# A pre-norm transformer layer on 8 cores: diagonal and full attention pairs in turn, projection groups over three quarters of a head, later weight loads and scale rows

**Profiler page.** The page is one execution under the profiler, slowest core; times in us unless marked ns, Lnnn a source line. Parts: engine busy times, 40 slices in busy tenths (PEclk is TensorE's granted clock), DMA queues, the critical chain, the costliest instruction groups (busy, mean ns, idle before and its releaser), DMA issues.

```text
span 5139.6 us, 61039 instructions; the slowest of 8 cores (5116.5 to 5139.6 us)
## 1 busy us (share of the span) xinstructions
PE 4864.1 (95%) x22702; PEld 2212.0 (43%) x23078; DVE 2932.9 (57%) x3535; ACT 1726.6 (34%) x2348; POOL 174.0 (3%) x304
## 2 busy tenths in 40 slices
PE   6989999999688999998999999999999999999999
PEld 3434434443333444444444444444444444444444
DVE  4545677777666545546646565677887864224120
ACT  3421356665555676673133333111111110000000
POOL 0000000000000000000000000000000000000000
PEclk9999999999899999999999999999999999999999
DMA  6757767678654333444677776578778736566543
GB/s 162 171 126 202 181 187 190 186 195 212 161 143 119 135 134 132 160 147 129 170 230 233 213 225 194 180 200 208 220 210 205 217 139 208 176 199 213 169 148 103
DMA packets 461816, 916.43 MB, mean 178 GB/s; under 512 B 134738, under 2 KB 243284, under 8 KB 424532
## 3 DMA queue, kind: packets, MB, share of 16 engines
q1 hardware_dynamic: 363332, 625.11, 42.5%
q0 software_dynamic: 70800, 211.86, 15.1%
q10 hardware_dynamic: 27392, 75.51, 5.2%
HBM read 767.67 MB, written 169.87 MB: 182 GB/s over the span
## 4 chain that ended last, share of the span: by engine, by line
PE 82%; DVE 10%; DMA 3%; ACT 2%; issue 2%; POOL 0%; ACTq 0%; DVEq 0%; SPq 0%; another core or an unknown queue 0%; POOLq 0%
PE big L84 39%; PE pb L84 21%; PE p2b L84 18%; DVE p_rinv L84 4%; PE p1b L84 4%; DVE p_cw L84 1%; DMA p_W<-WvT 1%; DVE p_lnS L84 1%; DVE att L84 1%; DMA p_R<-wuT 1%; ACT p_rinv L84 1%; DMA att<-vd 1%; DVE p_x L84 1%; ACT att L84 1%; DVE p_xr L84 1%
## 5 line engine op out<-in xcount | busy, mean ns | idle before, releaser
L84 PE MATMUL big<-p_xiT,p_wg 128*128 128x512 bf16 x4013 | 921.4, 380 | 4.4
L84 ACT ACTIVATE att<-big,g_negB 128x1024 bf16<-128x1024 f32 (+3 forms) x640 | 630.6, 985 | 314.3 <-PE big L84 305.5
L84 PEld LDWEIGHTS big<-p_xiT,p_wg 128*128 128x128 fp8e4 x4096 | 401.5, 98 | 482.9 <-issue 2.7
L84 PE MATMUL pb<-p_xiT,p_wg 128*128 128x512 bf16 x2008 | 460.0, 379 | 4.8 <-DVE p_hm L84 2.7
L84 PE MATMUL p2b<-p_xiT,p_wg 128*128 128x512 bf16 x2006 | 460.0, 379 | 4.4 <-DVE p_Cg L84 2.2
L84 ACT ACTIVATE p_ab<-p_hb 128x512 f32<-128x512 f32 x256 | 161.4, 630 | 782.1 <-DVE p_hb L84 782.1
L84 PE MATMUL pb<-att 128*128 128x512 bf16 (+3 forms) x1261 | 344.5, 354 | 35.1 <-DVE att L84 33.8
L84 PE MATMUL big<-att 128*128 128x512 bf16 (+3 forms) x1250 | 342.7, 355 | 27.8 <-DMA att<-vd 18.6
L84 PE MATMUL p2b<-att,g_onesb 128*128 128x512 bf16 (+3 forms) x1259 | 343.9, 354 | 11.2 <-ACT p_rinv L84 8.6
L84 ACT ACTIVATE p_sg<-p_tg 128x512 f32<-128x512 f32 x256 | 161.1, 629 | 549.7 <-DVE p_tg L84 549.7
L84 DVE TENSOR_SCALAR p_wp<-p_wf,p4a_tau 128x2048 bf16<-128x2048 f32 x184 | 236.6, 1286 | 179.8 <-DMA p_wf<-wgT 144.3
(11 more groups left out here) (220 smaller groups left out, 5906.3 us busy)
## 6 DMA issues: line engine op xcount, KB each, us to landing
p_R<-wgT SPq DMA_DIRECT2D x128, 512.0 KB, 4.5
p_R<-wuT SPq DMA_DIRECT2D x128, 512.0 KB, 4.6
p_wm<-wdT POOLq DMA_DIRECT2D x64, 1024.0 KB, 7.8
hd<-p_hb SPq DMA_DIRECT2D x256, 256.0 KB, 5.8
p_wf<-wdT SPq DMA_DIRECT2D x64, 1024.0 KB, 6.1
p_wf<-hd POOLq DMA_DIRECT2D x64, 1024.0 KB, 8.9
p_wg<-wdtd SPq DMA_DIRECT2D x128, 512.0 KB, 5.1
p_wf<-wgT SPq DMA_DIRECT2D x60, 1024.0 KB, 12.0
```

Source lines behind the costliest of these rows:

```text
L84: real = getattr(eng, meth)(*a, **k)
```

**Old kernel.**

| | before |
|---|---|
| times of 3 runs | 5138.81, 5708.78, 5764.25 us (median 5708.78) |
| profiled execution: its own time, and its span | 5141.18 us, 5139.6 us |
| span of the 8 cores | 5116.5 to 5139.6 us |
| TensorE (PE) busy | 4864.1 us (95%) |
| VectorE (DVE) busy | 2932.9 us (57%) |
| ScalarE (ACT) busy | 1726.6 us (34%) |
| mean granted TensorE clock, core 2 | 0.984 |

**Task.**

```python
# x: (4, 4096, 2048) f32; 16 heads of 128; d_ffn 8192
x = x + attn(_layernorm(x), Wq, bq, Wk, bk, Wv, bv, Wo, bo)
x = x + ffn(_layernorm(x), w_gate, w_up, w_down)

def attn(x, ...):
    q, k, v = (split(x @ W.T + b) for W, b in ((Wq, bq), (Wk, bk), (Wv, bv)))
    q, k = _apply_rope(q, cos, sin), _apply_rope(k, cos, sin)
    scores = jnp.einsum('bhqd,bhkd->bhqk', q, k) / jnp.sqrt(128.)
    scores = jnp.where(causal[None, None], scores, -1e30)
    out = jnp.einsum('bhqk,bhkd->bhqd', jax.nn.softmax(scores, axis=-1), v)
    return out.transpose(0, 2, 1, 3).reshape(b, s, D_MODEL) @ Wo.T + bo

def _weight_quant(w):            # one scale for the whole matrix, ternary
    scale = jnp.clip(jnp.mean(jnp.abs(w)), EPS, None)
    return jnp.clip(jnp.round(w / scale), -1.0, 1.0) * scale
def _act_quant(x):               # one scale for each row, 8 bits
    scale = 127.0 / jnp.clip(jnp.max(jnp.abs(x), axis=-1, keepdims=True), EPS, None)
    return jnp.clip(jnp.round(x * scale), -128.0, 127.0) / scale
def _bitlinear(x, w):
    return jnp.einsum('...i,oi->...o', _act_quant(x), _weight_quant(w))
def ffn(x, w_gate, w_up, w_down):
    return _bitlinear(_silu(_bitlinear(x, w_gate)) * _bitlinear(x, w_up), w_down)
```

**Patch.** Five edits. (1) The diagonal pairs of a head take turns with the first four full pairs, where they came first. (2) In group 1 the projection groups begin at head 4, with two in heads 6, 9, 12 and 15, where heads 1 to 14 had one and head 15 two; groups 2 and 3 keep one a head and two at the end. (3) The fill rate is such that a head's groups are through in three quarters of its steps: 3 (or 6) matmuls a step for 2 in group 1, 2 for 2 in group 2, 2 for 1 in group 3. (4) The 16 loads of the output weights come every sixth step up to step 95, where they came every fourth up to step 63. (5) Rows of scales are multiplied a unit or two later than they were, in the last stripe with the quantisation of h one unit later, and the last of them two column blocks later in the down projection.

```diff
--- before.py
+++ after.py
@@ -843,7 +843,8 @@
 
         def pairs_of(t):
             diag = [(8 * t + j, 8 * t + 4 + j, j * 128) for j in range(4)]
-            return diag + [(2 * i, 2 * i + 1, None) for i in range(4 * t)]
+            full = [(2 * i, 2 * i + 1, None) for i in range(4 * t)]
+            return [p for i in range(4) for p in (diag[i:i + 1] + full[i:i + 1])] + full[4:]
 
         scfree = [(sS, 0), (sS, 0)]
         Efree = [None] * NEB
@@ -981,6 +982,14 @@
         pend = {0: xr_load(0), 1: xr_load(1)}
 
         fillq = []
+        ngrp = [0]
+
+        def groups_at(t, h):
+
+            if t == 1:
+                return 0 if h < 4 else 1 + (h % 3 == 0)
+            return 0 if h == 0 else 1 + (h == NH - 1)
+
         steps = []
         for n, (t, h) in enumerate(heads):
             pl = pairs_of(t)
@@ -1071,12 +1080,12 @@
                 if t == NW_OWN - 1 and 1 <= h <= 8 and i % 8 in (0, 4, 6):
                     tern0(2 * (h - 1) + i // 8, (0, 4, 6).index(i % 8))
                 kt = kv_of(n)[0]
-                if t > 0 and h > 0 and i == 0:
-                    fillq.extend(wo_group(t - 1, h - 1, 0))
-                    if h == NH - 1:
-                        fillq.extend(wo_group(t - 1, 15, 0))
+                if i == 0 and t > 0:
+                    for _ in range(groups_at(t, h)):
+                        fillq.extend(wo_group(t - 1, ngrp[0] % 16, 0))
+                        ngrp[0] += 1
                 if i == 0:
-                    fillrate = -(-len(fillq) // np_)
+                    fillrate = -(-4 * len(fillq) // (3 * np_))
                 bank = big[g % 2]
                 wait(T, scfree[g % 2])
                 if i == 0:
@@ -1110,7 +1119,7 @@
                 consume(g - LAG)
             if epi:
                 epilogue()
-            if g < 64 and g % 4 == 3:
+            if g < 96 and g % 6 == 5:
                 wait(G, (sS, sS.v))
                 wo_load(1)
             if g in (8, 16):
@@ -1475,7 +1484,7 @@
                             bk = 4 + i % 4
                             if u >= 5 and u % 4 == 1:
                                 dtok, bankfree[bk] = h_max(u // 4 - 1, bk, bankfree[bk])
-                            if u >= 6 and u % 4 == 2:
+                            if u >= 7 and u % 4 == 3:
                                 bankfree[bk] = h_row(u // 4 - 1, bk, dtok, bankfree[bk])
                             if u == 3:
                                 wait(G, (sV, sV.v))
@@ -1493,11 +1502,11 @@
                             if w3 == 0:
                                 xi_load(3)
                                 dtok = gate_cols(3)
-                            elif w3 == 1:
+                            elif w3 == 3:
                                 row_mm(4 + i % 4, dtok, bankfree[4 + i % 4])
                                 gate_row(3, 4 + i % 4)
                                 bankfree[4 + i % 4] = (sV, sV.v)
-                            w3 = w3 + 1 if w3 < 1 else None
+                            w3 = w3 + 1 if w3 < 3 else None
                         if i == 110:
                             mean_down(4 + i % 4, bankfree[4 + i % 4])
                             bankfree[4 + i % 4] = (sV, sV.v)
@@ -1545,8 +1554,8 @@
                         sS.inc(Sc.activation(abb[e][:], h[:], AF.Abs))
                         htoks.setdefault((w, fw), []).append((hs, hs.v))
                         hfree[i % 3] = [(hs, hs.v), (sS, sS.v)]
-                        if fw == NFW - 1 and u >= 7:
-                            q_do(last15[(u - 7) // 4])
+                        if fw == NFW - 1 and u >= 8:
+                            q_do(last15[(u - 8) // 4])
                             q_load()
                         if fw == NFW - 1 and u % 4 == 3:
                             last15.append(utok)
@@ -1570,7 +1579,7 @@
             ofree = [None] * 4
             bfree = bankfree
             wait(Sc, *x1free[0], *x1free[1], *[(s, s.v) for s in x1sem])
-            for g in range(9, 16):
+            for g in range(8, 16):
                 q_do(last15[g // 4])
                 q_load()
             kw = 0
@@ -1613,6 +1622,7 @@
                         downdone[w] = (sT, done)
                     if w == 0 and dmc == 0:
                         dtok, bfree[4] = h_max(3, 4, bfree[4])
+                    if w == 0 and dmc == 2:
                         bfree[5] = h_row(3, 5, dtok, bfree[5])
                     if w < NW_OWN - 1:
                         for _ in range(2):
```

**Outcome.** Change in run time: -0.89%.

| | before | after |
|---|---|---|
| lowest time of a run, us | 5135.75 | 5091.73 |
| profiled execution: its own time, its span, us | 5141.18, 5139.6 | 5092.92, 5091.4 |
| ratio to the kernel before | 1 | 0.9911, 95% interval 0.9882 to 0.994 |
| span of the 8 cores, us | 5116.5 to 5139.6 | 5067.0 to 5091.4 |
| PE, DVE, ACT busy, us | 4864.1, 2932.9, 1726.6 | 4868.4, 2935.4, 1727.1 |

The engines do the same work as before, in less time.

What follows compares the result with a forecast made beforehand. TensorE was taken to bound the kernel, so only its idle or low-clock time could be won. The terms 9 + 14 + 4 + 9 + 14 - 6 - 4 gave 40 us off 5139: 5099 us, range 5075 to 5127.

Steps and rivals of the forecast that it cites:

- the order: Attention: context matmuls' waits on masks shrink, 9 us off, mostly group 3; layer norm pieces ahead of masks cost 4 us.
- the fill: Group 1 of attention: most projection waits for the one bank fall, 14 us off, plus 4 us of low clock.
- the loads: Group 0: moving 5 of 16 weight loads to group 1 wins 9 us; the last part's late issue costs 6 us.
- the rows: Behind attention: TensorE's waits of 12.3 and 12.0 us for diagonal matrices mostly hidden a unit later, 14 us off.
- The way to the other side: VectorE pieces over 2 us between diagonal steps hold up masks in most heads of groups 1 to 3: 5155 us.

**Why the prediction was right, and where it was not.**

The prediction was 5099 us, 40 us less, and about 45 us less were measured (ratio 0.9911, 0.9882 to 0.994). Outcome and size were right, but the sum held by luck: of its terms the order was forecast at 5 us and gave 41, the fill at 18 and gave 6, the loads at 3 and gave nothing, the rows at 14 and cost 6. The main cause of the gain is the new order of the pairs: put alone into the kernel before, it gave a ratio of 0.9921 (0.9898 to 0.9943), about 41 us. On top of it all other edits together are worth 1 us by the medians of the cores (5081.7 and 5080.8 us) and 5 us by the ratios, both within the spread of chips and intervals, since they win and lose about the same. Without the new order they are worth 19 us (5107.2 for 5126.0 us): the order and the fill in good part win the same time, and only one of them gets it.

**The order of the pairs, forecast at 9 us and 4 back.** This was the mis-sized step: the order is worth 41 us. The prediction saw only the waits for masks, which fell by 16 us (33.8 to 17.9) with the order alone, most in group 3 as forecast. It missed that the order also decides when the pieces of layer norm reach VectorE, and feared them as a cost. With the order alone and no change to the fill, the waits of the projection matmuls for the residual sum, whose evacuation frees their one bank, fell by 17 us (39.7 to 22.7). In one place of group 1, read in both timelines, one of two reductions of layer norm, 2.3 us each, had moved ahead of the reciprocal, where both had stood right before that evacuation, and the wait was 2.0 us for 4.8. That this is so at every such wait, and how the 41 us divide between masks and residual sum, was not tried apart.

**The fill over three quarters of a head, forecast at 14 us and 4 of low clock in group 1.** The waits for the residual sum fell as forecast, from 39.7 to 12.0 us over attention, though 17 us of that go with the order alone. The time did not follow: with the new order and the old loads in both, group 1 took 225.0 us with the new fill and 223.6 with the old, groups 1 to 3 together 875.0 and 876.3 us, and the part behind attention was 5 us shorter: 6 us in all, for the 18 forecast. The step that failed was to take a vanished wait for time won. TensorE now waits three times in group 1, some 4 us each, for exponentials; in the kernel before it seems to have had projection matmuls to do while ScalarE was held up. That these three are ScalarE standing for layer norm's variance on VectorE (13.3 us in three waits) is read from the trace and was not tried apart.

**The later weight loads, forecast at 9 us won and 6 us paid.** Right in both places, with the cost a little low: with the loads alone put back, group 0 was 10 us longer and group 1 was 9 us shorter (110.5 for 100.4 us, 225.0 for 234.4). Six of the 16 loads moved behind the steps of group 0, not five. DMA work moved out of a stretch bound by it was paid for again, because the last part was issued in the step before its use and TensorE waited 7.9 us for it.

**The rows of scales a unit or two later, forecast at 14 us won.** Wrong in sign. The waits for the diagonal matrices fell from 24.3 to 2.7 us, but the row of scales of the fourth token window was now copied out by VectorE behind products that waited for buffers, and TensorE stood 26.5 us for that copy. With the place of this one row put back, the median of cores fell from 5080.8 to 5070.1 us, so it costs 11 us; the later rows as a whole, with the old fill, cost 6 us behind attention (2769.8 for 2763.7 us). The stall starts on the sync queue. Sixteen transposing loads took 26 us to issue, with the stores of h behind them; with these loads spread out, four after each store, the wait was 11.3 us. The prediction asked when the input of the row would be ready, and not what stood before the row in the order of the engine that copies it out. The Trainium skill says on the page "DMA: Bandwidth & Descriptors", in the section "Issuing engines are not separate DMA queues", that the time on the sequencer to initiate a DMA "is usually small relative to the DMA itself". For transposes this case differs: a median of 1.23 us on the queue for each (1.63 us as the mean of this run of 16), against a median of 4.6 us from issue to landing, so that a run of them is a 26 us block for what is queued behind.

**The way to the other side, forecast at 5155 us.** Pieces of layer norm between the diagonal steps were to hold up masks in most heads. They did not: the waits for masks fell by half, from 33.8 to 17.9 us, with the order alone.

**What to carry to other kernels.**

In a kernel whose engines run in program order, the order of long and short steps sets when side work reaches the second engine; here one line that set short steps and pieces of side work apart was worth 41 us, and slack given to the bank, with all other edits, 19 us without that line and at most 5 on top of it. Two edits that hide the same wait do not add up. When a wait is to be hidden by putting an instruction later, follow it through each engine that takes part: what stands ahead of its read-out there, and which queue has to free that first. Judge such an edit by the length of the stretch, since a wait can vanish and the stretch get no shorter.

**What the runs showed of the hardware.**

- DMA_TRANSPOSE instructions on the sync queue took 1.23 us each to issue at their median and up to 4.4 us, a run of 16 taking 26 us in all, where the issue of a plain store of h took 0.32 us at its median. Nothing else on that queue went meanwhile.
- After a long wait TensorE can run at the lower of its two clock levels for a while: after the 26.46 us wait the granted clock was 0.50, and the next 16 matmuls took 6.25 us and the 16 behind them, at 1.00, 3.62 us; behind a wait of 4.76 us in the kernel before and one of 2.01 us with the order alone it was 0.50 too, and two matmuls took 1.01 us, where 0.59 is usual. Behind a wait of 1.40 us in group 1 of the changed kernel two took 0.59 us. So a wait can cost more than its length. The Trainium skill, page "TensorE: Matmul & The Clock Gate", section "What's actually happening", has the same two levels, 1.2 GHz after idling and 2.4 GHz under load, and the traces agree.
